# Expert tiles of 256 rows replaced by a mix of 256 and 128 rows in three sorted mixture-of-experts blocks

### Which function is being tuned?

```
for each layer:
    xn = layernorm(x)
    s  = mixer(xn)            # L0 linear attention, L1 state space, L2 and L3 softmax attention
    x  = x + s * silu(ffn(xn))
```

```
L0: p = softmax(xn @ gate_w + gate_b); top 2, weights p / (sum + 1e-9)
    y_e = gelu(xn @ ew1[e] + eb1[e]) @ ew2[e] + eb2[e]        # 128 -> 512 -> 128
    ffn = xn + shared_mlp(xn) + sum of weight * y_e over the token's two experts
L1: e = argmax(xn @ wr + br);  ffn = gelu(xn @ w1[e] + b1[e]) @ w2[e] + b2[e]   # 128 -> 512 -> 128
L2: top 2 of the logits, weights softmax of the two
    y_e = ((xn @ w0[e] + b0[e]) * silu(xn @ w1[e] + b1[e])) @ w2[e] + b2[e]    # 128 -> 256 -> 128
```

### Which lines change?

The rows of an expert are rounded up to 128 (a unit) and no more to 256. The most units that can be needed are (8192 + 8 * 127) // 128 = 71 in layers 0 and 2, where 39 tiles of 256 rows were 78 units, and 39 in layer 1, where it was 46. They are covered by 28 tiles of 256 rows ("bigs", 12 in layer 1) and 15 tiles of 128 rows ("singles"): 43 tiles in place of 39, and 27 in place of 23. `tile_order` spreads them: in layers 0 and 2 mostly big, big, single; in layer 1 mostly single, big. In `slots` the bigs come first and the singles behind them. The route block gives each expert as many pairs of units as there are, in order of experts, up to the number of bigs, and the rest of its units are singles; this takes more VectorE operations, and `owner` has separate parts for the two kinds. In `sorted_experts_block` every operation takes the tile's own number of rows. Nothing else is different.

```diff
+def slot_units(tokens, top):
+    return (tokens * top + EXPERTS * (P - 1)) // P
+def tile_counts(tokens, top):
+    bigs = (tokens * top // P - EXPERTS) // HALVES
+    return bigs, slot_units(tokens, top) - HALVES * bigs
+def tile_order(bigs, singles):
+    order, placed = [], 0
+    for j in range(singles):
+        upto = (j + 1) * bigs // singles
+        order += [(i, HALVES * i, HALVES) for i in range(placed, upto)]
+        order.append((bigs + j, HALVES * bigs + j, 1))
+        placed = upto
+    return order
 # route_block
-            nc.gpsimd.iota(steps[:], pattern=[[ROWS, most]], base=0, channel_multiplier=0,
+            nc.gpsimd.iota(steps[:], pattern=[[P, most]], base=0, channel_multiplier=0,
...
             link(V.tensor_reduce(used[:], more[:], AX.X, ALU.add))
-            link(V.memset(first[:], 1.0))
-            link(V.tensor_tensor_scan(end[:], first[:], used[:], 0.0, ALU.mult, ALU.add))
+            link(V.tensor_reduce(pairs[:], more[:].rearrange("p e (m h) -> p e m h", h=HALVES)[:, :, :, HALVES - 1], AX.X, ALU.add))
+            link(V.memset(ones[:], 1.0))
+            link(V.tensor_tensor_scan(pair_sum[:], ones[:], pairs[:], 0.0, ALU.mult, ALU.add))
...
+            link(V.tensor_tensor_scan(end[:], ones[:], used[:], 0.0, ALU.mult, ALU.add))
             link(V.tensor_tensor(first[:], end[:], used[:], ALU.subtract))
...
-            link(V.scalar_tensor_tensor(place[:], first[:].unsqueeze(2).to_broadcast([P, E, T]), float(ROWS), place[:],
-                                        ALU.mult, ALU.add))
+            link(V.tensor_tensor(over_pairs[:], place[:], each(paired), ALU.is_ge))
+            link(V.tensor_tensor(over_pairs[:], over_pairs[:], each(first), ALU.mult))
+            link(V.tensor_tensor(place[:], place[:], each(pair_first), ALU.add))
+            link(V.tensor_tensor(place[:], place[:], over_pairs[:], ALU.add))
...
 # sorted_experts_block
-                rows = k.slots[i * ROWS:(i + 1) * ROWS, :].rearrange("(h p) d -> p h d", p=P)
-                sp.dma_start(xs[:, i % ROW_DEEP], rows).then_inc(x_in[i % ROW_DEEP], 16)
+                owner, unit, n = order[i]
+                rows = k.slots[unit * P:(unit + n) * P, :].rearrange("(h p) d -> p h d", p=P)
+                sp.dma_start(xs[:, i % ROW_DEEP, 0:n], rows).then_inc(x_in[i % ROW_DEEP], 16)
...
-                e = sp.value_load(k.owner[0:1, i:i + 1], min_val=0, max_val=EXPERTS - 1)
+                owner = order[i][0]
+                e = sp.value_load(k.owner[0:1, owner:owner + 1], min_val=0, max_val=EXPERTS - 1)
...
-                for h in range(HALVES):
+                for h in halves(i):
                     nc.gpsimd.indirect_dma_start(out=k.answers, ...
...
-                    ins = nc.tensor.matmul(up_ps[n % ring * sides + side][:, 0:ROWS], w[:, i % DEEP, at:at + P], xT[:, i % (AHEAD + 1), :],
+                    ins = nc.tensor.matmul(up_ps[n % ring * sides + side][:, 0:tile_rows(i)], w[:, i % DEEP, at:at + P],
+                                           xT[:, i % (AHEAD + 1), 0:tile_rows(i)],
...
-                nc.vector.tensor_copy(xT[:, i % (AHEAD + 1), :], turn_ps[i % 2][:, 0:ROWS]).then_inc(moved, 1)
+                nc.vector.tensor_copy(xT[:, i % (AHEAD + 1), 0:tile_rows(i)], turn_ps[i % 2][:, 0:tile_rows(i)]).then_inc(moved, 1)
```

More of the change, by code:

```diff
@@ L485, in route_block @@
     nc, T, E = k.nc, k.NT, EXPERTS
-    n_tiles, most = slot_tiles(T * P, top), T * P // ROWS
+    bigs, singles = tile_counts(T * P, top)
+    n_tiles, most = bigs + singles, T * P // P
     with ExitStack() as ctx:
@@ L599, in _ @@
                 link(V.tensor_copy(k.slot[:, j, :], m[:]))
-            link(V.tensor_tensor(past[:], tile_no[:].unsqueeze(2).to_broadcast([P, n_tiles, E]),
-                                 end[:].unsqueeze(1).to_broadcast([P, n_tiles, E]), ALU.is_ge))
+            for ends, a, e in ((pair_end, 0, bigs), (end, bigs, n_tiles)):
+                link(V.tensor_tensor(past[:, a:e, :], tile_no[:, a:e].unsqueeze(2).to_broadcast([P, e - a, E]),
+                                     ends[:].unsqueeze(1).to_broadcast([P, e - a, E]), ALU.is_ge))
             link(V.tensor_reduce(passed[:], past[:], AX.X, ALU.add))
@@ L664, in sorted_experts_block @@
     biases = up_width + down_width
-    width, most = packed.shape[2], k.most
+    width, units = packed.shape[2], HALVES * bigs + singles
     DEEP, ROW_DEEP, AT_DEEP, AHEAD = 4, 6, 8, 2
@@ L673, in sorted_experts_block @@
         y = st.sb("y", [P, Y_DEEP, HALVES, P])
-        own, at = st.sb("own", [P, most, HALVES]), st.sb("at", [P, AT_DEEP, HALVES], I32)
+        own, at = st.sb("own", [P, units]), st.sb("at", [P, AT_DEEP, HALVES], I32)
         named = st.sb("named", [P, AT_DEEP, HALVES])
@@ L685, in sorted_experts_block, with tile_rows, halves, spread_count @@
         LAST = n_tiles * chunks - 1
+        def tile_rows(i):
+            return order[i][2] * P
+        def halves(i):
+            return range(order[i][2])
+        def spread_count(i):
+            return y_base[i % Y_DEEP] + 16 * sum(order[j][2] for j in range(i % Y_DEEP, i + 1, Y_DEEP))
         @block.sync
@@ L717, in spread @@
                 pool.wait_ge(read, i + 1)
-                for h in range(HALVES):
+                for h in halves(i):
                     nc.gpsimd.indirect_dma_start(out=k.answers, out_offset=bass.IndirectOffsetOnAxis(at[:, i % AT_DEEP, h:h + 1], 0),
                                                  in_=y[:, i % Y_DEEP, h, :], in_offset=None).then_inc(y_out[i % Y_DEEP], 16)
-            nc.gpsimd.iota(own[:], pattern=[[ROWS, most], [P, HALVES]], base=layer * k.LAYER_ROWS, channel_multiplier=1,
+            nc.gpsimd.iota(own[:], pattern=[[P, units]], base=layer * k.LAYER_ROWS, channel_multiplier=1,
                            allow_small_or_imprecise_dtypes=True).then_inc(own_made, 1)
```

69 lines of the change are left out of this document (46 added, 23 removed).

### What did one profiled run look like?

How to read it: one execution, slowest core, us unless ns; L and a number is a source line. 1 busy time by engine, 2 the same in 40 slices (tenths; PEclk the granted TensorE clock), 3 DMA queues, 4 the chain that set the end, 5 groups by cost and what they waited for, 6 DMA issues and landing times. The chain is left out here.

```text
span 2394.1 us, 41718 instructions
## 1 busy us (share of the span) xinstructions
PE 2020.4 (84%) x14231; PEld 1316.9 (55%) x14231; DVE 1438.6 (60%) x4030; ACT 1187.7 (50%) x2412; POOL 468.5 (20%) x546
## 2 busy tenths in 40 slices
PE   3434998667859999999999999999979258999988
PEld 3223996546844555555555555555579224454547
DVE  4675222552247677677767677777556557777725
ACT  1222553333436666666666666666523313666663
POOL 0154552144420111111110000000036420000000
PEclk9866998888969999999999999999989656999999
DMA  3312662045451000000000000001057423232201
GB/s 131 118 55 80 229 231 101 19 139 172 170 169 27 10 10 10 10 10 10 10 8 1 1 1 1 1 1 54 1 166 257 131 75 113 67 127 68 65 4 36
DMA packets 120234, 173.07 MB, mean 72 GB/s; under 512 B 16136, under 2 KB 79344, under 8 KB 119584
## 3 DMA queue, kind: packets, MB, share of 16 engines
q1 hardware_dynamic: 108016, 141.38, 18.7%
q0 software_dynamic: 11584, 23.91, 2.9%
q10 hardware_dynamic: 432, 5.19, 0.5%
HBM read 68.27 MB, written 45.40 MB: 47 GB/s over the span
## 5 line engine op out<-in xcount | busy, mean ns | idle before, releaser
L1813 ACT ACTIVATE t_p<-t_p,t_low 128x512 f32<-128x512 f32 x512 | 369.3, 721 | 333.4 <-DVE t_low L1884 333.3
L1884 DVE CUSTOM_DVE_ANT_0 t_p<-bank,L_skewed 128x512 f32<-128x512 f32 x512 | 332.6, 687 | 276.8 <-PE bank L1706 276.8
L129 PE MATMUL pair<-ident,t_p 128*128 128x128 f32 x2048 | 279.9, 280 | 0.0
L129 PEld LDWEIGHTS pair<-ident,t_p 128*128 128x128 f32 x2048 | 219.1, 141 | 94.8 <-issue 92.6
L2221 ACT ACTIVATE alibi_p<-pair 128x1024 f32<-128x1024 f32 (+1 forms) x192 | 168.2, 884 | 121.4 <-PE pair L2108 120.9
L1963 POOL COPY t_wide<-t_inverse 128x512 f32<-128x512 f32 x64 | 39.1, 612 | 891.3 <-DVE t_inverse L1900 882.5
L2280 DVE CUSTOM_DVE_ANT_0 alibi_junk<-bank,alibi_later 128x512 bf16<-128x512 f32 (+1 forms) x256 | 150.5, 622 | 62.5 <-PE bank L2120 59.7
L1706 PEld LDWEIGHTS bank<-t_k_hi,t_q_hi 64*128 64x128 f32 x512 | 47.7, 183 | 161.5 <-issue 149.6
L1706 PE MATMUL bank<-t_k_hi,t_q_hi 64*128 64x512 f32 x512 | 127.9, 496 | 3.5 <-DVE t_low L1884 3.2
L2120 PE MATMUL bank<-alibi_k_aug,alibi_q_aug 32*128 32x512 f32 (+1 forms) x256 | 102.4, 519 | 32.5 <-DMA alibi_k_aug<-aug_k 14.8
L1728 PE MATMUL pair<-t_pT,t_v 128*64 128x512 f32 x512 | 123.8, 605 | 1.5 <-DVE t_hT L1907 1.5
(11 more groups left out here) (490 smaller groups left out, 4359.3 us busy)
## 6 DMA issues: line engine op xcount, KB each, us to landing
L0moe_w<-L_packed SPq DMA_DIRECT2D x39, 578.0 KB, 3.4
L2moe_w<-L_skewed SPq DMA_DIRECT2D x39, 450.0 KB, 3.1
L1moe_w<-L_packed SPq DMA_DIRECT2D x23, 578.0 KB, 3.4
alibi_q_aug<-aug_q SPq DMA_DIRECT2D x8, 1024.0 KB, 7.6
alibi_k_aug<-aug_k SPq DMA_DIRECT2D x8, 1024.0 KB, 7.1
L_skewed<-bias_table SPq DMA_DIRECT2D x16, 448.0 KB, 9.6
slots<-g ACTq DMA_DIRECT2D x3, 1690.0 KB, 11.5
L0moe_xs<-slots SPq DMA_DIRECT2D x39, 130.0 KB, 3.2
```

The lines of the kernel that those rows point to most:

```text
L129: last = nc.tensor.transpose(out[0:piece.shape[1], j * P:j * P + piece.shape[0]], piece, ident[0:piece.shape[0], 0:piece.shape[0]])
L1813: nc.scalar.activation(p[:, u % RING, :], p[:, u % RING, :], ACT.Exp, bias=low[:, u % 16:u % 16 + 1], scale=-1.0, accum_out=sums[:, n % 2, ...
L1884: nc.vector.tensor_tensor_reduce(out=p[:, u % RING, :], in0=score_ps[h][:], in1=skewed[:, (n % PAIRS) * 2 + h, start:start + SEQ], scale=- ...
```

### What were the times without the change?

| | |
|---|---|
| median of 3 runs | 2398.53 us (2396.59 to 2403.13) |
| span of the profiled execution | 2394.1 us |
| PE, DVE, ACT, POOL busy | 84%, 60%, 50%, 20% of the span |
| granted TensorE clock, mean over the span | 0.919 |
| L0moe, first to last matmul | 233 to 380 us, 39 tiles |
| L1moe | 562 to 650 us, 23 tiles |
| L2moe | 1760 to 1873 us, 39 tiles |

### What was predicted before the run?

TensorE was taken to bound the expert blocks: -36.1 for fewer units, +4.3 for layer 2's weight waits, -0.9 at the ends, +9.0 for routing, -23.7 in all. From 2398.5 this gave 2375 us, range 2367 to 2390.

### Faster or slower?

New time over old: 0.9941, so faster.

The changed kernel took 2387.0 us in the median of 5 runs (2380.59 to 2394.13), the kernel before 2398.53 beside it (5 runs, 2394.67 to 2403.84): ratio 0.9941 with a 95% interval of 0.9924 to 0.9958, so 11.5 us faster. Forecast were 2375 and a range of 2367 to 2390: the time lies in the range, but the gain is only half of the 23.7 forecast. A second set of the same two kernels gave 2383.03 (10 runs) beside 2404.87 (25 runs): 0.9905 [0.9875, 0.9934], 21.8 us faster. Both traces say which part of this belongs to the change.

The account below looks back on a forecast made before the run.

Parts of the forecast that it names:

- PE bounds the blocks of layers 0 and 1; seven units fewer, -13.1 each: Expert blocks of layers 0 and 1: TensorE without gaps, seven units fewer at 1.87 us, -13.1 us each.
- Route chains +4.5, hidden in layer 2: Route blocks: VectorE's chain 4.5 us longer, on the path in layers 0 and 1, covered by ACT in layer 2; +9.0.
- SyncE's cycle and the copies in layer 2, +4.3: Layer 2's expert block: weight copies 0.3 us late once per group, covering SyncE's 7.3 too; 14 groups, +4.3 (0 to +15.5).
- The rule of the Trainium skill: Layer 2's weight copies: HBM access up to 2 us at high load would add 29 us; not taken.
- Ends: End of layer 2's expert block: POOL ends 4.2 us after PE in place of 5.1, -0.9; layers 0 and 1 unchanged.
- the time between blocks: Gaps between blocks: a change by more than 2 us would show the forecast wrong.
- Sum: Whole kernel: -36.1 + 4.3 - 0.9 + 9.0 = -23.7 us.
- The median taken as 4.4 above the span, constant: Whole kernel: median of the runs 4.4 us above the profiled span of 2394.1, taken as constant.
- B: Rival, layer 2: PE stays the bound there too, so +4.3 goes; 2370 us, chance 0.25.
- C: Rival, layer 2: every weight copy lands after 3.9 us, +15.5 in place of +4.3; 2386 us, chance 0.15.
- D: Rival, all three expert blocks: SyncE's issue cycle makes every single last 2.44 us; +5.6, 2404 us, chance 0.10.

Follow-up runs that it names:

- run 7: Changed kernel with layer 2's row loads, from the seventh tile on, issued from ScalarE's queue, ahead of a tile's first activation or behind its second: 2384.51 and 2382.4 us.
- run 1: Changed kernel, but in layer 2 SyncE reads no expert from `owner` (no register load; weights of expert i modulo 8): 2376.23 us, ratio 0.9873.
- run 2: Changed kernel with five in place of four weight buffers in layer 2 alone: 2378.53 us, ratio 0.9884.
- run 8: Changed kernel with five weight buffers and late row loads on ScalarE's queue in layer 2: 2373.95 us issued ahead of the activation, 2375.07 behind.
- run 3: Changed kernel with layer 2 alone back to the old route and expert blocks, 39 tiles of 256 rows: 2391.81 us, ratio 0.9935.
- run 9: Changed kernel with all bigs first and the 15 singles behind them, in all three layers: 2395.18 us, ratio 0.9956.

### Why was the prediction right, and where it was wrong?

- **PE bounds the blocks of layers 0 and 1; seven units fewer, -13.1 each**: right. Measured -12.7 and -12.4 (means of two profiles each); no waits in singles; from the first up product to the last matmul 135.1 us in both profiles and 75.9 and 76.4, forecast 134 and 75 or 76. ScalarE's time for 128 columns, which the forecast had to leave open, is 0.37 (mean of 60 in layer 0), under PE's 0.44 for a chunk.
- **Route chains +4.5, hidden in layer 2**: right to 0.1 us, all three.
- **SyncE's cycle and the copies in layer 2, +4.3**: the step that was mis-sized. Layer 2's matmuls take 113.2 and 114.3 us from first to last, not 108 or 109. Against the time of the columns, PE waits 12.7 and 13.8 us in the two profiles after, 3.3 in that before: +9.4 and +10.5. The mechanism was the one named, a lead that four buffers no longer give; the size was wrong because the sum took the median landing, 3.1, for each group. The wait is one-sided: a copy that lands early gives nothing back, one of 4 to 5 us costs all that it is late. Tile by tile, from the fifth on, 8.9 and 10.2 us are lost after, 6.5 and 7.8 of them by landings over 3.1. Before, a lead of 4.2 covered even the longest landing on record, 3.9, so the trace of before showed the tail but not what it would cost. The other half of the step, that SyncE would be the one that is late, is the smaller half by run 7 and could be 4 us by run 1; with five buffers it is worth 107.3 against 104.2 (runs 2 and 8).
- The rule of the Trainium skill ("DMA: Bandwidth & Descriptors", section "Latency and other measured facts"), up to 2 us of access at high load: it would have made every landing longer by 1.8. By the forecast's own groups that is 14 x 1.8, 25 us more than forecast; the 29 given there are over the time of the columns. The medians stayed at 3.1 to 3.3 up to a DMA share of 0.83, so it wasn't so. Single landings of 5.0 and 5.2, 2 us over the median, are of that size, but they came beside a packet of the queue `instruction`, not with a higher share.
- **Ends**: -0.9 in layer 2 failed, POOL's tail is 5.0. But the gap from each of the three expert blocks to the next block became shorter, by 0.6, 1.3 and 0.6 us in both pairs of profiles, 2.5 in all, which was not in the sum. With layer 2's last tile a big again (run 3) its gap is the 10.1 of before, so it comes with the last tile's size; by what step was not looked for. Each gap alone stays under the 2 us that I gave the time between blocks; the three together don't.
- **Sum**: -23.7 forecast, -21.2 in the start of layer 3's attention (mean of two pairs). -12.7 - 12.4 + 9.0 - 0.1 - 2.5 are -18.7; the other 2.5 us are small differences between two profiles of one kernel too (the norm block of layer 2 ended 18.9 and 15.9 us ahead of the route block in the two profiles before).
- **The median taken as 4.4 above the span, constant**: wrong in its form. What stands between a trace and a median here is not an offset (a run's own time is 1.8 above its own span before and 2.1 after) but the attention of layer 3, 395 to 418 us. The two sets of medians differ by 10 us over the same two kernels, 11.5 and 21.8, and this is the only block whose length differs by as much between the two profiles of the kernel before or of the changed one. The timed runs agree: taken at the same granted clock, 0.914 to 0.916, the median is 2403.7 before (28 runs of three sets) and 2385.3 changed (6 runs), 18 us apart.
- **Rivals.** B (no waits in layer 2) fell. C gave 2386, and 2387.0 was measured, but not for its reason: not every copy takes 3.9, the medians say 3.1; layer 2 lost 5 to 6 us of the 11 that C takes, and most of the rest of the 12 between forecast and measurement goes with the attention's clock. That the time came out inside the range is in part luck: no term of the range was for that clock. D's price was right, 2.44 forecast for a single and 2.32 to 2.34 measured (run 9), and it decides only where singles stand in a row.

What stays open: whether the packets of the queue `instruction` make the landings of 4 to 5 us, as the profiles suggest (in both profiles before, the longest landing, 3.9, was the 26th copy, which had one begin 0.2 us after its issue); what SyncE's cycle costs with four buffers; and what makes the clock fall in the attention in one execution and not in the next.

### What carries over to other kernels?

Where a transfer's lead shrinks, price the wait from the distribution of its landings against the new lead, not from the median; a lead that just covers the longest landing hides the tail's cost. For a transfer that lands late, look at what else the DMA engines carried in its window. When tiles shrink, look for what is paid by the tile (a register load, two issues, a buffer), and mix small tiles among large ones or deepen the buffers. Before a profile of one execution is set against a median, take out the blocks whose clock differs from run to run; two profiles of the unchanged kernel tell which these are.

### What was not expected of the hardware?

- The granted clock fell from 2.4 to 1.2 GHz in the middle of the attention of layer 3, where PE is busy for 46 to 48 of 50 us, for 3 to 41 us at a time and at different places from execution to execution. In 4 of 14 profiles it didn't fall until the last 5 us of the block, which then took 394.6 to 396.9; in 5 it fell once for 10 us early on and again near the end, 400.5 to 403.8; in the other 5 it was low for 27 us and more, 409.1 to 418.4.
- An issue of a load from ScalarE's queue takes 0.34 to 0.42 us of ScalarE's time. It costs nothing behind an activation, and about 0.33 us of the critical path ahead of one, though ScalarE is busy for only 36% of the time (run 8).
- At a DMA share of 0.83 and 276 GB/s the median landing of 450 KB was 3.3 us, against 3.1 at 0.76: it rises little up to there, and the maximum, 4.2, was below those of profiles with less load (5.0, 5.2).
- A packet of the queue `instruction` that begins in the first 2 us of a 450 KB copy goes with a landing of 4.0 us in the median in place of 3.1, and of 5.2 at the most (fourteen copies in eight profiles). There are six such packets in layer 2's block of 120 us.
